# Graph network of four layers: sums, a branch, a variance and edge features moved in the engines' orders

## The edit

It has four parts.

- *Last-run sums.* ScalarE does 7 of the 25 sums first (5 before), and then 3 after each of the groups 0 to 5 (2 after each of the groups 0 to 9 before). The link matmul stands behind group 6 in TensorE's order (`EA_RUN` is 7, was 11), and waits for `lasts` at 26 instead of a semaphore of its own. The squares stand behind group 9.
- *First variance and root.* `first_variance` leaves its place behind the scans and takes that of `first_scale`, behind `top_d`; `first_scale` stands behind the bounds, ahead of the wait for the turned places. The root stands on ScalarE behind group 42 (behind group 36 before), past the first sigmoid. The other path calls both as well.
- *SyncE's branch.* The wait for the stored places stands within both paths, behind the branch.
- *Features between pairs.* The loops of four tiles are replaced by pairs of tiles, written out, with one or two groups after each pair. All groups up to 67 stand before the last tile.

```diff
--- before.py
+++ after.py
@@ -270,8 +270,8 @@
 
         EA_BLOCKS = -(-CJ * D // L)
         EA_GROUPS = [(c, a, min(4, EA_BLOCKS - a)) for c in range(J // CJ) for a in range(0, EA_BLOCKS, 4)]
-        EA_FIRST, EA_RUN, EA_END, EA_FLAG, EA_SORT = 4, 11, 37, 40, 46
-        EA_BETWEEN = (46, 48, 50, 53, 56, 59, 61, 64)
+        EA_FIRST, EA_RUN, EA_SQUARE, EA_END, EA_FLAG, EA_STD, EA_SORT = 4, 7, 10, 37, 40, 43, 46
+        EA_BETWEEN = (46, 48, 50, 52, 53, 55, 57, 58, 60, 62, 64, 66, 68)
         EARLY = EA_FLAG // 4
 
         ea_v = edge_attr.rearrange("(p j) f -> p (j f)", p=P)
@@ -399,7 +399,6 @@
             for a, b in SPLIT:
                 sp.dma_start(edge_place.rearrange("(p j) c -> p (j c)", p=P)[a:b], place[a:b].rearrange("p j c -> p (j c)")
                              ).then_inc(S["place_out"], 16)
-            sp.wait_ge(S["place_out"], 32)
             way = path(sp)
 
             def load_rows(p, tables):
@@ -445,6 +444,7 @@
                 sp.wait_ge(S["out_in"], 32)
 
             with sp.If(way < 1):
+                sp.wait_ge(S["place_out"], 32)
                 for a, b in ((0, 80), (80, BT * JT)):
                     sp.dma_start(placed[a:b], edge_place.rearrange("(b r p) c -> r b (p c)", r=BT * JT, p=P)[a:b]).then_inc(S["place_back"], 16)
 
@@ -672,16 +673,15 @@
                     act.wait_ge(S["lasts"], s + 1)
                     last = act.activation(picked[:, s, :], picked[:, s, :], ACT.Copy, accum_out=run_end[:, s:s + 1])
                     if s == T - 1:
-                        last.then_inc(S["ends_ready"], 1)
-            last_run_sums(0, 5)
-            for g in range(EA_RUN):
+                        last.then_inc(S["lasts"], 1)
+            last_run_sums(0, 7)
+            for g in range(EA_RUN - 1):
                 turned_features(g, g + 1)
-                last_run_sums(5 + 2 * g, 7 + 2 * g)
+                last_run_sums(7 + 3 * g, 10 + 3 * g)
+            turned_features(EA_RUN - 1, EA_SQUARE)
             act.wait_ge(S["centred"], 1)
             act.activation(base[:, :, :], h[:, :, :], ACT.Square).then_inc(S["squared"], 1)
-            turned_features(EA_RUN, EA_END)
-            std_of_var(1)
-            turned_features(EA_END, EA_FLAG)
+            turned_features(EA_SQUARE, EA_FLAG)
             turned_logits(EARLY - 1)
             act.wait_ge(S["z_back"], 1)
             act.activation(wpa[:, 0:EARLY * CJ, 1], ps[0:P, 4, 0:EARLY * CJ], ACT.Sigmoid).then_inc(S["pa_ready"], 1)
@@ -703,7 +703,9 @@
             with act.If(way < 1):
                 act.activation(ident_h, ident[:, :], ACT.Copy).then_inc(S["turn_in"], 1)
                 act.activation(rep2[:, :, :], iota_h[:, 0:OW].unsqueeze(2).to_broadcast([L, OW, 2]), ACT.Copy).then_inc(S["rep_ready"], 1)
-                turned_features(EA_FLAG, len(EA_GROUPS))
+                turned_features(EA_FLAG, EA_STD)
+                std_of_var(1)
+                turned_features(EA_STD, len(EA_GROUPS))
                 turned_logits(J // CJ - 1)
                 act.wait_ge(S["z_back"], 2)
                 act.activation(wpa[:, EARLY * CJ:, 1], ps[0:P, 5, EARLY * CJ:J], ACT.Sigmoid).then_inc(S["pa_ready"], 1)
@@ -1031,7 +1034,6 @@
             for s in range(T):
                 last = vec.tensor_tensor_scan(runs[:, s, :], same, hits[:, s, :], carry[:, s:s + 1], ALU.mult, ALU.add)
             step(last)
-            first_variance()
             step(vec.tensor_tensor(picked, hits, runs, ALU.mult))
             n = T // 2
             while n >= 3:
@@ -1101,7 +1103,7 @@
                 fast(vec.tensor_reduce(tops[0:NTOP, 0:1], ps[0:NTOP, 3, 2 * D:2 * D + P], AX.X, ALU.max))
                 fast(vec.tensor_scalar(tops[0:NTOP, 0:1], tops[0:NTOP, 0:1], 1e-30, None, ALU.max))
                 vec.tensor_scalar(top_d, ident[0:NTOP, 0:NTOP], tops[0:NTOP, 0:1], None, ALU.mult).then_inc(S["top_d"], 1)
-                first_scale()
+                first_variance()
                 vec.wait_ge(S["top_all"], 1)
                 fast(vec.tensor_copy(tops[:, :], ps[:, 4, 0:NTOP]))
                 vec.tensor_scalar(tops[:, 0:3], tops[:, 0:3], float(D), None, ALU.mult)
@@ -1125,6 +1127,7 @@
                 fast(vec.reciprocal(bound[:, 1:2], backs[:, 3:4]))
                 fast(vec.tensor_scalar(bound[:, 0:1], bound[:, 1:2], -10.0, None, ALU.mult))
                 fast(vec.tensor_scalar(bound[:, 1:2], bound[:, 1:2], 10.0, None, ALU.mult))
+                first_scale()
                 vec.memset(lane_c[:, :, JT:JP], 0.0)
                 vec.memset(col_c[:, :, JT:JP], 0.0)
                 vec.memset(load_c[:, :, JT:JP], 0.0)
@@ -1506,7 +1510,7 @@
             pe.matmul(ps[0:P, 0, 0:P], ones[0:P, 0:P], first_d, start=True, stop=True).then_inc(S["sums_ps"], 1)
             edge_logits(EA_FIRST, EA_RUN)
             pe.wait_ge(S["sums_in"], 2)
-            pe.wait_ge(S["ends_ready"], 1)
+            pe.wait_ge(S["lasts"], T + 1)
             pe.matmul(ps[0:P, 1, 0:T], link_m, run_end, start=True, stop=True).then_inc(S["sums_ps"], 1)
             edge_logits(EA_RUN, EA_END)
             pe.wait_ge(S["sums_in"], 3)
@@ -1554,18 +1558,17 @@
                         last = pe.matmul(ps[:, bank, bass.ds(o, W2)], to_lane[par][:, k // 2, :, k % 2], to_col[par][:, k // 2, :, k % 2],
                                          start=False, stop=True, skip_group_check=True)
                     last.then_inc(S["sorted"], 1)
-                def sort_tiles(first, n, bank):
-                    with pe.Fori(0, n // 2) as i:
-                        for u in range(2):
-                            sort_tile(i * 2 + (first + u), (first + u) % 2, (i * 2 + (first + u - 1), bank), (i * 2 + (first + u), bank))
+                def sort_pair(first, bank):
+                    for t in (first, first + 1):
+                        sort_tile(t, t % 2, (t - 1, bank), (t, bank))
                 sort_tile(0, 0, (0, 3), (0, 3))
                 edge_logits(*EA_BETWEEN[0:2])
-                for k in range(1, 4):
-                    sort_tiles(4 * k - 3, 4, 3)
+                for k in range(1, 7):
+                    sort_pair(2 * k - 1, 3)
                     edge_logits(*EA_BETWEEN[k:k + 2])
                 sort_tile(TA - 1, (TA - 1) % 2, (TA - 2, 3), (TA - 1, 4))
-                for k in range(4, 7):
-                    sort_tiles(TA + 4 * (k - 4), 4 if k < 6 else 2, 4)
+                for k in range(7, 12):
+                    sort_pair(TA + 2 * (k - 7), 4)
                     edge_logits(*EA_BETWEEN[k:k + 2])
                 sort_tile(T - 1, (T - 1) % 2, (T - 2, 4), (T - 2, 4))
 
```

## What the kernel has to compute

```python
h = relu(ln(x)); x = x + appnp(h)      # 10 rounds: h = 0.9 * norm * segsum((h * norm)[src], dst) + 0.1 * h0, norm = deg ** -0.5
h = relu(ln(x)); x = x + attention(h)  # q, k, v; exp(clip(q.k, -10, 10)) by head, summed over the edges of a node
h = relu(ln(x)); x = x + sage(h)       # h @ W_self.T + b + mean over edges(weight * h[src]) @ W_neigh.T + b
h = relu(ln(x)); x = x + review(h)     # pa = sigmoid(edge_attr @ ps_w.T); segsum(pa * (h * cj)[src], dst) * ci
```

## Where the time went without the edit

| | us |
|---|---|
| median of 3 runs | 1238.45 |
| range of the runs | 1238.22 to 1241.88 |
| the profiled execution's own time | 1255.07 |
| its span, first to last instruction | 1253.3 |
| TensorE matmuls busy | 967.4 (77%) |
| VectorE busy | 961.5 (77%) |
| ScalarE busy | 600.1 (48%) |
| GpSimd busy | 662.5 (53%) |
| mean granted clock of TensorE | 0.851 of full speed |

### One profiled run, no edit

One profiled execution on the slowest core, in us unless ns is written; L12 is line 12 of the kernel. 1 busy time (PEld: TensorE's weight loads), 2 busy tenths in 40 slices (PEclk: granted clock), 3 DMA queues, 4 the chain that ended last, 5 costly groups with the idle time before them and its releaser, 6 DMA issues.

```text
span 1253.3 us, 32626 instructions
## 1 busy us (share of the span) xinstructions
PE 967.4 (77%) x12003; PEld 732.8 (58%) x12003; DVE 961.5 (77%) x1247; ACT 600.1 (48%) x1503; POOL 662.5 (53%) x446
## 2 busy tenths in 40 slices
PE   4967577887999999999994767877772777727773
PEld 3645456776444544545543667877772777727763
DVE  8887878888565555565446499999998689978996
ACT  5531027777111111111101477878784389838984
POOL 1008888888788888888788889988100000000000
PEclk9977786555999999999995688888896589978998
DMA  8643214555222222222303388777834877728774
GB/s 167 130 104 74 53 28 165 191 191 153 57 71 69 83 70 69 83 70 83 67 2 111 117 275 276 265 270 267 301 137 172 341 289 282 279 83 291 282 299 137
DMA packets 73565, 202.18 MB, mean 161 GB/s; under 512 B 36667, under 2 KB 37467, under 8 KB 73509
## 3 DMA queue, kind: packets, MB, share of 16 engines
q1 hardware_dynamic: 57300, 186.25, 41.3%
q10 hardware_dynamic: 2465, 13.60, 4.8%
q0 software_dynamic: 13744, 1.59, 4.1%
HBM read 155.30 MB, written 45.63 MB: 160 GB/s over the span
## 4 chain that ended last, share of the span: by engine, by line
PE 42%; DVE 34%; issue 15%; DMA 4%; ACT 3%; DVEq 2%; SPq 0%; ACTq 0%
PE ps L1640 24%; DVE arena L982 4%; PE ps L1592 4%; DVE arena L948 4%; DVE arena L936 4%; DVE arena L957 3%; PE ps L1495 2%; DVE arena L1032 2%; PE ps L1452 2%; DVE arena L962 2%; PE ps L1437 2%; DMA base_room<-ohd_table 2%; DVE h_room L962 2%; PE ps L1482 2%; DMA hl_room<-in_edge_attr_dram 2%
## 5 line engine op out<-in xcount | busy, mean ns | idle before, releaser
L561 POOL DMA_INDIRECT w_table<-wpa,slot_i x425 | 657.1, 1546 | 218.3 <-issue 218.3
L1640 PE MATMUL ps<-arena,hl_room 125*128 125x500 f16 (+1 forms) x1750 | 342.7, 352 | 2.6 <-DVE hl_room L1218 2.0
L1437 PE MATMUL ps<-arena 125*128 125x64 f16 (+1 forms) x3900 | 232.0, 211 | 87.4 <-ACT arena L606 52.5
L1640 PEld LDWEIGHTS ps<-arena,hl_room 125*128 125x128 f16 x1750 | 155.7, 97 | 162.6 <-issue 4.6
L1437 PEld LDWEIGHTS ps<-arena 125*128 125x128 bf16 x3900 | 178.8, 103 | 93.4 <-ACT arena L606 50.5
L701 ACT ACTIVATE part_room<-ps 128x500 f16<-128x500 f32 (+1 forms) x70 | 38.0, 543 | 306.6 <-PE ps L1640 247.4
L1227 DVE SCALAR_TENSOR_TENSOR part_room<-ps,part_room 128x500 f16<-128x500 f32 (+1 forms) x70 | 43.6, 622 | 149.2 <-ACT part_room L701 143.6
L1442 PE MATMUL ps<-arena 125*128 (+1 forms) x1300 | 136.1, 205 | 0.0
L606 ACT ACTIVATE arena<-ps 128x384 f32<-128x384 f32 x325 | 130.9, 504 | 7.9 <-PE ps L1442 6.2
L632 ACT ACTIVATE arena<-ps,part_room 128x64 f32<-128x64 f32 x500 | 107.9, 339 | 18.6 <-PE ps L1437 10.9
L1442 PEld LDWEIGHTS ps<-arena 125*128 125x128 bf16 x1300 | 114.7, 108 | 0.5
(11 more groups left out here) (266 smaller groups left out, 1468.6 us busy)
## 6 DMA issues: line engine op xcount, KB each, us to landing
hl_room<-slot_rows SPq DMA_DIRECT2D x49, 832.0 KB, 4.3
arena<-slot_rows SPq DMA_DIRECT2D x38, 832.0 KB, 15.8
arena<-ohd_table SPq DMA_DIRECT2D x26, 832.0 KB, 5.0
arena<-ohs_table SPq DMA_DIRECT2D x25, 832.0 KB
base_room<-ohd_table SPq DMA_DIRECT2D x24, 832.0 KB, 5.9
hl_room<-in_edge_attr_dram ACTq DMA_DIRECT2D x17, 750.0 KB
ohs_table<-xs_room SPq DMA_DIRECT2D x25, 448.0 KB
ohs_table<-xs_room SPq DMA_DIRECT2D x25, 384.0 KB
```

Of the source, the lines that this page charges most:

```text
L561: pool.indirect_dma_start(w_table, bass.IndirectOffsetOnAxis(slot_i[:, u:u + 1], 0), wpa[:, u], None).then_inc(S[f"w_out{g % 2}"], 16)
L1437: last = pe.matmul(ps[:, m % RING, o:o + b - a], slots[:, k * L:(k + 1) * L], rhs, start=(i == 0), stop=(i == 1))
L1640: last = pe.matmul(ps[:, c, 0:w], hl[0:P, u, s, :], adj[:, s, c * CH * P:c * CH * P + w], start=(s == 0), stop=(s == T - 1))
```

## A guess before measuring

The prediction took VectorE's wait for the link's carry, then VectorE's row and sort stalls, as the bound. It summed -6.5 - 1.9 - 0.1 - 4.6 - 0.5 = -13.6 us, from median 1238.45 to 1224.8 us, range 1219 to 1232.

## Measured

Faster: a run takes 1.0% less time than it did.

| | us |
|---|---|
| changed kernel, median of 6 runs | 1229.61 (1225.73 to 1232.72) |
| before, median of 6 runs beside it | 1241.30 (1238.22 to 1244.62) |
| ratio | 0.9897, 95% interval 0.9866 to 0.9928 |
| profiled execution of the changed kernel | 1228.04, span 1226.3 |
| once more, 10 runs | 1231.59; ratio 0.9929, interval 0.9900 to 0.9957 |

The change makes the kernel faster. The 16 runs of both times have a mean of 1230.6, and the runs of before beside them 1241.3: 10.7 us, or 0.9%. The forecast was 13.6 us less than before (1224.8), its range 1219 to 1232. The median of the second time, 1231.59, lies in it by 0.4 us.

What follows compares the result with a forecast made beforehand.

Steps and rivals of the forecast that it cites:

- What bounds it: Before 37.18 us VectorE idles 6.59 us for the link's carry, held by a feature load; moving sums and link gains 6.5 us.
- The slip of the loads: Feature loads behind groups 3 and 7 slip by about 1.4 and 3.3 us; cost 0, up to 3 us without cover.
- First variance: Between scans and products: 1.9 us gained, 0.1 more at the flag; the scale fits into VectorE's 7.11 us wait for places.
- The estimate of 0.6 us by that page: At group 43: a table switch of 2.66 us would delay its copy 1.8 us and cost TensorE about 0.6 us.
- SyncE's branch: At the places' reload: about 1 us of branching runs beside the store; reload 1 us sooner, gain 0, at most 1 us.
- The start of the sort: The sort's first comparison comes near 98.3 us, 8.5 us sooner, from 6.5 + 1.9 + 0.1.
- Features between pairs: In the sort loop: stalls on tiles fall from 7.1 to about 2.5 us (-4.6), the wait before the last tile by 0.5.
- Passing through to the end: After the sort: GpSimd's scatter leaves 100 us of slack before layer two, so the 13.6 us gain reaches the end.
- Rival (b): In the sort loop: the high clock holds and all stalls go, 17.0 us gained, 1221.4 us; chance 0.12.
- (a): In the sort loop: pairs bring nothing, TensorE stays at the low clock; only 8.5 us gained, 1230.0 us; chance 0.16.
- (c): Before the flag: loads slip, features up to group 39 end behind VectorE's row; up to 3 us lost, 1227.8; chance 0.06.
- (d): In the sort: TensorE holds it for feature loads before groups 48 to 64; slower, 1242 us or more; chance 0.03.

Runs made afterwards that it cites:

- the profiles' second pair: The kernel before and the changed kernel, both files unchanged, each run and profiled once more: 1242.12 us and 1231.59 us (10 runs each).

## Looking back

### Why the prediction was right

- *What bounds it* was read rightly. The link's carry was the path, and the load of group 8 held it. The 6.5 us came as 6.7, and the timed runs of this part alone say 7.2. The centring ends last now, as forecast. What the reading left out is that about 2 of these 6.7 us were TensorE's low clock behind its wait for that load.
- *The slip of the loads* costs nothing. The features up to group 36 end at 70.2, a little ahead of the forecast 70.5 to 72.4; group 8 starts at 29.87 and 30.50 in the two profiles, where 30.3 to 31.8 was forecast. With group 42 moved the flag's matmul was 0.8 us late in its one profile, which cost nothing, as forecast.
- *First variance*: 1.9 us at the products in every profile, but no timed comparison shows them at the end. The scale fits into the wait for the places: 2.96 us are left behind it, and 2.55 in the kernel with this part alone. Group 42's copy ends at 87.27 and the table load starts at 87.28, so no drain shows (the Trainium skill, ScalarE: Activation LUTs, What ACT_TABLE_LOAD costs, has 1.38 us more for it). The estimate of 0.6 us by that page did not come: TensorE went through groups 43 to 45 without a gap.
- *SyncE's branch* is hidden: nothing in time alone. The prediction had no row for its 1 us of branching; by the means over all profiles the reload is issued 1.3 us sooner (6.1 us after the flag instead of 7.4), though each order scatters by about 3 us.
- *The start of the sort* came 1.1 us sooner than the sum (97.2 for 98.3), and 0.9 in the second profile (97.4). This is chance and not the change: 0.9 us in the first profile is VectorE's shorter idle time after the flag (1.24 for 2.12), which the second doesn't have (2.55). There TensorE came to its high clock sooner, and needed 9.1 us from its answer to VectorE (line 1535) to the turning, against 10.3 in the first.
- *Features between pairs* is the term that was mis-sized, both ways. What is left of stalls on tiles was put at 2.5 us and is 0.2 to 0.7. What there was to gain was taken from one execution with 7.1 and 3.6 us of waits; other executions of the old order have 3.1 to 5.1 and 2.9. So 5.1 us were forecast, the profiles give 3.6 to 4.3, and the timed runs 1 to 3 with some 2.5 to 3.7 to each side. The prediction's sentence that none of its steps depends on where the profiled execution's 16.6 extra us are was wrong here: about 4 of them lie in the sort, and 10 in the adjacency stage.
- *Passing through to the end* holds: the profiles' second pair gains 13.9 us at the reading and 13.6 at the end. Over the 16 timed runs it is 10.7. The difference of 2.9 us to the forecast is the pairs' term, the variance's that no timed run shows, and scatter; no run separates them. By the means the first six runs gave 12.0 us and the next ten 9.9; that the first came so near to the forecast is in part luck.

Rival (b), that all stalls go, came true in the profile of the changed kernel. Its time of 1221.4 did not, since the stalls it removed are smaller in a usual execution. Rivals (a), (c) and (d) fell: TensorE had its high clock in most of the pairs, the flag's matmul found the features done in both profiles of the changed kernel, no load was late before a tile, and the waits of line 1155 were under a microsecond.

The version with the lowest times is the one with groups 43 to 45 behind the turned places, at 0.9879 (0.9854 to 0.9905) of before.

### What to carry to other kernels

An instruction that feeds the critical engine may not stand, in an in-order queue, behind work that waits for a transfer: dealing the 25 sums out over earlier groups was worth 7 us, and made the start of that stage even from one execution to the next. A wait of TensorE costs more than its length: behind idle times of 2.4 us and more for that load its next groups took up to 1.8 times as long. Filler work belongs in an engine's gaps in portions smaller than its gap, and first where the engine idles anyway, as TensorE did for 4 us before the first tile. And a stall that is to be priced from a trace should be priced from two: a stage whose waits depend on TensorE's clock had 10.7 us of them in one profile, and 6.0 in the next of the same file.

### What was not expected of the hardware

The adjacency stage has no changed instruction, and yet its main part (from 192.6 to 304.8 in the first profile of before) took 112.2 us there and 102 to 105 in the others. These are the busy times, in the columns of the earlier trace rows, of that stage in the two profiles of before and in the changed kernel's first, in this order.

```profile
192.00:304.00 112.00, 88.43 (x1300) 84.32 (x1300) 95.07 (x100) 87.95 (x200) 94.02 (x60) 0.53 0.57 191
```

```profile
189.00:291.00 102.00, 80.60 (x1296) 76.02 (x1293) 92.99 (x100) 87.47 (x200) 84.62 (x58) 0.64 0.62 210
```

```profile
175.00:277.00 102.00, 79.45 (x1300) 74.83 (x1300) 93.58 (x101) 87.79 (x200) 84.63 (x58) 0.67 0.61 210
```

The number of instructions is the same. In the first the mean granted clock is 0.53 (of 1 for 2.4 GHz, so the 1.2 GHz level nearly throughout), in the others 0.64 and 0.67, as the clock goes back and forth between the levels; TensorE was busy for 79% of the time in the first and for 79 and 78% in the others. VectorE's work is about the same (95.1, 93.0 and 93.6 us), so it was idle for 16.9 us of the first stretch and for 9.0 and 8.4 of the others: 8 of the 10 us are waits behind TensorE's slower matmuls, 2 are in its own instructions. Nothing in the order of the instructions tells the first from the second, which are one file.

Over all fourteen profiles this part is the longer the lower its mean clock: 102.2 us at 0.67, 102.9 to 103.5 at 0.63 and 0.64, 104.3 to 105.3 at 0.58 to 0.62, and 112.2 at 0.53. The last step is larger than all others together. In the first profile GpSimd's transfers were slower as well (94.02 / 60 = 1.57 us each, against 1.46 in the two others), which TensorE's clock doesn't explain. So that the length goes with the clock is shown; what made this one execution slow stays open.
